# Two layer norms taken chunk by chunk on ScalarE and the VectorE, and the last two experts run by halves of the tokens

## The chip, the cores and the metric

One Trainium2 chip, eight NeuronCores, all running the same program on their own data: each core takes 512 of the 4 x 1024 tokens. Nothing is exchanged between cores. The metric is the device time in microseconds of the slowest core. Engines are named as in the profile: PE is the TensorE, ACT is ScalarE, DVE is the VectorE, POOL is GpSimd, SP is the engine that issues the DMAs here.

## What is computed

```python
x = layernorm(x + mixer(x))          # no gain or shift; eps 1e-5; over the 128 channels
x = layernorm(x + experts(x))

def mixer(x):                         # 128 channels in, 192 inside
    u, z = split(x @ W_in.T)
    u = silu(depthwise_conv3(u) + b)
    dt = softplus(u @ dt_w.T + dt_b)
    e = exp(A * dt)
    y = cumsum(u * dt * e, over the tokens) * e + u * Dp
    return (y * silu(z)) @ W_out.T

def experts(x):                       # 8 experts, top 2 by softmax score, and one shared expert
    c = top-2 softmax weights of x @ gate.T, zero elsewhere
    return sum_k c_k * ((silu(x@W1_k + B1_k) * (x@W3_k + B3_k)) @ W2_k + B2_k) + shared(x)
```

All nine experts are computed for all tokens; the products of the experts are taken as three float32r products of high and low parts (`mm3`).

## The kernel before

The 512 tokens of a core are four chunks of 128 (`NCH`), or two halves of 256 (`HALF`). The order on every engine is written out by hand at the end of each engine's function, and each cross-engine dependence is a semaphore.

The part around the first norm. PE adds the last contribution of the mixer, `project_y_a(i)`, for the two chunks of half `i`. The result lies token-major in PSUM (128 tokens as partitions, 128 channels and 8 gate scores as columns), two chunks in one bank: `psA` holds chunks 0 and 1, `psZA` chunks 2 and 3. `center` is I - 1/128 and is folded into all weights that lead to this sum, so its mean over the channels is zero already. The DVE takes the statistics (`x1_stats`, `x1_mean_var`), ACT makes 1/sqrt(var + eps) as exp(-0.5 ln(.)) (`x1_inv_std`), the DVE normalises (`norm_x1`), PE transposes the result to channel-major (`turn_x1`) and ACT (`high_x1`) and the DVE (`low_x1`) split it into high and low parts, with which the first expert begins (`first_expert_high`). Between `project_y_a(1)` and `turn_x1(0)` PE runs eight products of zeros (`keep_warm`), each of which is two records in the trace.

Then PE runs the experts: `expert_1(k)` is the first layer of expert k, ACT applies the silu, the DVE multiplies (`expert_gate`, `expert_weigh`), ACT makes the high part (`split_h`) and the DVE or POOL the low part (`low_h`), and `expert_2(k)` adds the second layer of both halves to `ps_sum`. The last second layers come in the order 3, 4, 5, 6, 8, 7.

The end. `add_x1(i)` on the DVE adds the residual to half `i` (tile `fin`, channel-major), `turn_sum(i)` on PE transposes it back, the DVE takes the statistics of four chunks and means and variances (`sum_stats`, `sum_mean_var`), ACT takes the inverse deviation, the DVE normalises all four chunks, and SP stores each half when its two chunks are ready. The DVE's order is

```python
            for i in range(2):
                add_x1(i)
            for i in range(2):
                for c in (2 * i, 2 * i + 1):
                    sum_stats(c)
                sum_mean_var(i)
            for i in range(2):
                norm_sum(i)
```

Of the kernel before, what the change touches and what calls it, by code (L numbers as in the profile page):

```python
# [41 lines left out]
def build(nc, lead_1, lead_2, w_z, w_dt, w_out_gate, w13, w2, b2, out):  # L42
# [14 lines left out]
    with ExitStack() as ctx:  # L57
# [6 lines left out]
        def sem(name):  # L64
# [46 lines left out]
        stats, mv, rstd = sb("stats", [P, NCH, 6]), sb("mv", [P, NCH, 2]), sb("rstd", [P, NCH])  # L111
# [15 lines left out]
        stats2, mv2, rstd2 = sb("stats2", [P, NCH, 6]), sb("mv2", [P, NCH, 2]), sb("rstd2", [P, NCH])  # L127
# [4 lines left out]
        psZA, psZC = psum("psZA", [P, T]), psum("psZC", [P, T])  # L132
# [4 lines left out]
        ps_carry = psZC[:, T - 1:T]  # L137

        ps_out = tuple(bank[:, 0:2 * DS].rearrange("p (c n) -> p c n", c=2) for bank in (psA, psZA))
        ps_turn = psC[:, 0:HALF], psZC[:, 0:HALF]  # L140
        ps_fold_gate, ps_fold = psZC[:, 0:NE], psZC[:, NE:NE + 2 * DS].rearrange("p (t n) -> p t n", t=2)
        ps_weights = psDF
        ps_sum, ps_fin = (psDC[:, 0:HALF], psC[:, 0:HALF]), (psDF[:, 0:HALF], psDO[:, 0:HALF])
        ps_c = (psZA[:], psA[:, 0:T])

        bank_of = [0, 1, 2, 3] + [1 - k % 2 for k in range(4, NX)]
        g_banks, u_banks = (psDF, psDO, psDC, psZA[:]), (psA[:, T:2 * T], psZC[:], psA[:, 0:T], psC[:])
        ps_g, ps_u = [g_banks[b] for b in bank_of], [u_banks[b] for b in bank_of]

# [28 lines left out]
        x1_sums_done, x1_mean_ready, x1_rstd_ready = (sem(n) for n in (  # L178
            "x1_sums_done", "x1_mean_ready", "x1_rstd_ready"))
        x1_log_ready, fin_log_ready = sem("x1_log_ready"), sem("fin_log_ready")  # L180
        x1_ready, x1_turned, x1_high, x1_copied, x1_low = (sem(n) for n in (
            "x1_ready", "x1_turned", "x1_high", "x1_copied", "x1_low"))
# [10 lines left out]
        fin_mean_ready, fin_rstd_ready, out_ready, stored = (sem(n) for n in (  # L193
            "fin_mean_ready", "fin_rstd_ready", "out_ready", "stored"))
# [16 lines left out]
        def _(sp):  # L211
# [11 lines left out]
            for i in range(2):  # L223
                sp.wait_ge(out_ready, 2 * i + 2)
                sp.dma_start(o_chunks[i], o_tm[:, 2 * i:2 * i + 2]).then_inc(stored, 16)
# [3 lines left out]
        def _(pe):  # L229
# [6 lines left out]
            def keep_warm(dst, n):  # L236

                for _ in range(n):
                    pe.matmul(dst[:, 0:P], nothing, nothing, start=True, stop=True)  # L239

# [25 lines left out]
            def project_own():  # L266
# [3 lines left out]
                project(psZA[:], wz_sb[:, IN_ZA], x_own).then_inc(z_projected, 1)  # L270
# [132 lines left out]
            def expert_1(k):  # L403

                pe.wait_ge(w13_low, k // GROUP + 1)
                if k == 2:
                    pe.wait_ge(scores_scaled, 1)
# [710 lines left out]
```

## Time and profile before

| | us |
|---|---|
| median of 3 runs | 57.25 (57.19 to 57.39) |
| the profiled execution, its own time | 57.01 |
| its span on the slowest core (core 4) | 55.0 |
| spans of the eight cores | 54.5 to 55.0 |
| granted clock, mean of each core | 0.97 to 0.99 |
| PE busy, of the span | 49.2 (90%) |
| DVE busy | 39.0 (71%) |
| ACT busy | 34.4 (63%) |
| POOL busy | 25.0 (45%) |

The span runs from the first to the last instruction of core 4; the time of the execution is 2.0 us longer, for what lies around it. The profiled execution is 0.24 us under the median of the runs. Times in rows are microseconds from the start of the span. A matmul's end is modelled.

### The profile page before, as it was taken

The numbers are of one execution on the slowest core, as the hardware profiler recorded it, in microseconds if no ns is written. First come the engines' busy times: TensorE is split into PE (matmuls) and PEld (weight loads), VectorE is DVE, ScalarE is ACT, GpSimd is POOL, SyncE is SP. The second block draws the span as 40 slices with busy tenths as digits, with TensorE's granted clock in tenths as the row PEclk, the third lists the DMA queues.
The fourth block names the chain that finished last, engine by engine and source line by source line (L and its number), as shares of the span: only waits on it lengthen the run. The fifth ranks groups of instructions, "written<-read, shape, count | busy, mean of one in ns | idle before, by whom it ended". The sixth has DMA issues, their size and how long they took to land.

```text
span 55.0 us, 919 instructions; the slowest of 8 cores (54.5 to 55.0 us)
## 1 busy us (share of the span) xinstructions
PE 49.2 (90%) x300; PEld 38.4 (70%) x300; DVE 39.0 (71%) x98; ACT 34.4 (63%) x60; POOL 25.0 (45%) x40
## 2 busy tenths in 40 slices
PE   4999999999999999999999999999999999995000
PEld 4994372242579999999698888887889989972000
DVE  0000569999368599989888989295999699838930
ACT  4400387989979999405489976629890887910600
POOL 6988940594000369999980000007919538000000
PEclk9999999999999999999999999999999999999995
DMA  0499798995000000000000000000000000000033
GB/s 0 80 327 229 192 266 249 304 285 212 5 0 12 0 0 0 0 6 0 0 0 0 0 0 0 0 0 6 0 0 12 0 0 0 0 0 0 0 95 95
DMA packets 1988, 3.27 MB, mean 59 GB/s; under 512 B 192, under 2 KB 1216, under 8 KB 1984
## 3 DMA queue, kind: packets, MB, share of 16 engines
q1 hardware_dynamic: 1984, 3.22, 20.7%
q8 instruction: 2, 0.03, 0.2%
q14 instruction: 2, 0.02, 0.1%
HBM read 2.95 MB, written 0.26 MB: 59 GB/s over the span
## 4 chain that ended last, share of the span: by engine, by line
PE 79%; DVE 11%; ACT 3%; issue 1%; DVEq 1%; ACTq 0%
PE psD L239 10%; PE psC L239 7%; PE psD L234 5%; PE psD L233 5%; PE psD L232 5%; PE psD L276 4%; DVE conv L680 3%; PE psA L242 3%; DVE conv L665 3%; PE psD L281 2%; PE psA L330 2%; PE psC L232 2%; PE psC L234 2%; PE psC L233 2%; PE psA L326 2%; PE psD L292 2%
## 5 line engine op out<-in xcount | busy, mean ns | idle before, releaser
L1043 POOL TENSOR_TENSOR h_l<-conv,h_h 128x512 fp32r<-128x512 f32 x2 | 2.6, 1307 | 8.8 <-ACT h_h L599 8.8
L239 PE MATMUL psD<-const-float32-0.0 128*128 128x128 f32 x32 | 5.7, 352 | 0.8 <-PEq L1111 0.8
L592 ACT ACTIVATE s_act<-psD,lead 128x512 f32<-128x512 f32 x8 | 5.4, 685 | 1.0 <-PE psD L234 0.5
L239 PEld LDWEIGHTS psD<-const-float32-0.0 128*128 128x128 f32 x32 | 5.4, 261 | 0.7 <-issue 0.7
L893 DVE CAST pick_r<-pick 128x1024 fp32r<-128x1024 f32 x1 | 0.8, 755 | 6.1 <-POOL pick L983 6.1
L239 PE MATMUL psC<-const-float32-0.0 128*128 128x128 f32 x32 | 4.7, 282 | 0.0
L504 ACT ACTIVATE conv<-psA,lead 128x512 f32<-128x512 f32 x2 | 1.5, 768 | 4.4 <-PE psA L242 4.4
L239 PEld LDWEIGHTS psC<-const-float32-0.0 128*128 128x128 f32 x32 | 4.0, 191 | 0.1
L1027 POOL TENSOR_TENSOR w_l<-w_raw,w_h 128x768 fp32r<-128x768 f32 x2 | 3.6, 1806 | 0.0
L1043 POOL TENSOR_TENSOR h_l<-term,h_h 128x512 fp32r<-128x512 f32 x2 | 2.6, 1300 | 1.9 <-ACT h_h L599 1.9
L1004 POOL TENSOR_TENSOR decayed_z_c<-ae,sz_c 128x256 f32<-128x256 f32 x1 | 0.7, 727 | 5.9 <-ACT ae L537 5.9
L276 PE MATMUL psD<-xconv,wdt_sb 128*128 128x512 f32 x6 | 3.4, 645 | 0.0
L665 DVE SCALAR_TENSOR_TENSOR conv<-psA,lead,conv 128x511 f32<-128x511 f32 (+1 forms) x4 | 3.0, 748 | 0.5 <-ACT conv L504 0.5
L242 PE MATMUL psA<-lead 128*128 128x512 f32 x4 | 2.9, 822 | 0.0
L599 ACT ACTIVATE h_h<-conv 128x512 fp32r<-128x512 f32 x3 | 1.9, 628 | 1.5 <-DVE conv L863 1.5
L232 PE MATMUL psD<-x1h,w_h 128*128 128x512 f32 x7 | 2.8, 406 | 0.0
L233 PE MATMUL psD<-x1h,w_l 128*128 128x512 f32 x7 | 2.8, 395 | 0.0
L234 PE MATMUL psD<-x1l,w_h 128*128 128x512 f32 x7 | 2.8, 395 | 0.0
L599 ACT ACTIVATE h_h<-term 128x512 fp32r<-128x512 f32 x3 | 1.9, 630 | 1.3 <-DVE term L863 1.3
L701 DVE TENSOR_TENSOR psD<-dt,xconv 128x512 f32<-128x512 f32 x3 | 2.0, 695 | 0.9 <-ACT dt L529 0.9
L232 PE MATMUL psD<-h_h,w_h 128*128 128x256 f32 x9 | 2.5, 281 | 0.0
L232 PE MATMUL psC<-h_h,w_h 128*128 128x256 f32 x9 | 2.5, 280 | 0.0
(230 smaller groups left out, 159.4 us busy)
## 6 DMA issues: line engine op xcount, KB each, us to landing
w_raw<-w_dram SPq DMA_DIRECT2D x3, 384.0 KB, 9.3
w_raw<-w_dram SPq DMA_DIRECT2D x1, 576.0 KB, 8.8
lead<-lead_dram SPq DMA_DIRECT2D x1, 352.0 KB, 3.7
lead<-lead_dram SPq DMA_DIRECT2D x1, 288.5 KB, 4.2
out_dram<-o_tm SPq DMA_DIRECT2D x2, 128.0 KB, 1.9
wdt_sb<-w_dt_dram SPq DMA_DIRECT2D x1, 224.0 KB, 4.9
wout_gate<-w_out_gate_dram SPq DMA_DIRECT2D x1, 132.0 KB, 5.8
wz_sb<-w_z_dram SPq DMA_DIRECT2D x1, 96.0 KB, 4.1
```

Of the source, the lines that this page charges most:

```text
L232: pe.matmul(dst, wh, mh, start=start, stop=False)
L233: pe.matmul(dst, wl, mh, start=False, stop=False)
L234: return pe.matmul(dst, wh, ml, start=False, stop=stop)
L239: pe.matmul(dst[:, 0:P], nothing, nothing, start=True, stop=True)
L242: return pe.matmul(dst, weights, x, start=True, stop=True)
L276: return pe.matmul(dst, wdt_sb[:, cols], xconv[:, u], start=start, stop=stop)
L592: act.activation(s_act[:, k % 2], ps_g[k], ACT.Silu, bias=b13[:, 0, k:k + 1]).then_inc(g_silu_done, 1)
L599: act.activation(h_h[:, k], h[k], ACT.Copy).then_inc(hidden_high[k], 1)
L665: dve.scalar_tensor_tensor(out=conv[:, u, at], in0=src, scalar=const(u, w), in1=conv[:, u, at], op0=ALU.mult, op1=ALU.add).then_inc(convol ...
L701: dve.tensor_tensor(ps_dt[u], dt[:, u], xconv[:, u], ALU.mult).then_inc(dt_weighed[u], 1)
L1027: pool.tensor_tensor(group(w13_l, g), group(w13_raw, g), group(w13_h, g).bitcast(F32), ALU.subtract).then_inc(w13_low, 1)
L1043: pool.tensor_tensor(h_l[:, k], h[k], h_h[:, k].bitcast(F32), ALU.subtract).then_inc(hidden_low[k], 1)
```

## The change

Five things are done together.

1. PSUM. `psZA` and `psZC` become one tensor `psZ` of two banks, and `ps_out` has each chunk in a bank of its own. The fold of the output weights and the carry move to `psC`; the banks of the first layers are dealt anew; the sums go to `psZC` and `psA`. The zero products that run while `ps_out` is in use add zero to it (`keep_warm_adding_zero`), in the same number as before.
2. First norm. ACT squares chunk 1 with a sum over the row (`square_x1`; the sum of squares over 128 is the variance, as the mean is zero); the DVE takes the statistics of chunks 0, 2 and 3. Both engines normalise, with a product alone and no subtraction: ACT chunks 1, 0 and 3, the DVE chunk 2. `project_y_a`, the statistics and the turns signal by chunk. The eight zero products ahead of `turn_x1(0)` become three, and one stands between the two turns.
3. `psC`, where `turn_x1(0)` puts its result, is now also the bank of expert 1's first product (`ps_g[1]`), so `expert_1(1)` waits for `copy_x1(0)` ahead of it.
4. The last two second layers, of experts 8 and 7, run by halves: 8 and 7 for half 0, then 8 and 7 for half 1.
5. Second norm. `turn_sum` multiplies by `center` in place of the identity, so the turned sum has mean zero, each chunk in a bank of its own and with a signal of its own. ACT squares chunks 0 and 1, the DVE takes the statistics of 2 and 3; the DVE normalises chunks 0, 1 and 2, ACT chunk 3.

The core of the diff:

```diff
+        ps_out = tuple(bank[:, c * T:c * T + DS] for bank in (psA, psZ) for c in range(2))
+        ps_fin = [ps[:, 0:P] for ps in (ps_g[7], ps_u[7], ps_g[8], ps_u[8])]
...
             def turn_sum(i):
+
                 pe.wait_ge(fin_ready, i + 1)
                 for c in (2 * i, 2 * i + 1):
-                    last = pe.transpose(ps_fin[i][:, c % 2 * P:(c % 2 + 1) * P], fin[:, c * P:(c + 1) * P], ident[:])
-                last.then_inc(fin_turned, 1)
+                    pe.matmul(ps_fin[c], fin[:, c * P:(c + 1) * P], center[:, 0:P],
+                              start=True, stop=True).then_inc(fin_turned, 1)
...
-            keep_warm(psDF, 8)
+            keep_warm(psDF, 3)
             turn_x1(0)
+            keep_warm(psDF, 1)
             turn_x1(1)
...
-            for k in (3, 4, 5, 6, 8, LAST):
+            for k in (3, 4, 5, 6):
                 expert_2(k)
+            for i in range(2):
+                expert_2(8, (i,))
+                expert_2(LAST, (i,))
...
+            def square_x1():
+
+                act.wait_ge(out_projected, 2)
+                act.activation(squares[:, 0], ps_out[1][:, 0:P], ACT.Square, scale=P ** -0.5,
+                               accum_out=mean_var[:, 0, 2:3]).then_inc(x1_squared, 1)
...
+            def norm_x1(c):
+                act.wait_ge(x1_rstd_ready, c // 2 + 1)
+                act.activation(r[:, c], ps_out[c][:, 0:P], ACT.Copy, scale=rstd[:, c:c + 1]).then_inc(x1_ready[c], 1)
+
+            def square_sum(c):
+                act.wait_ge(fin_turned, c + 1)
+                act.activation(squares[:, c + 1], ps_fin[c], ACT.Square, scale=P ** -0.5,
+                               accum_out=var2[:, c:c + 1]).then_inc(fin_squared, 1)
...
+            square_x1()
             x1_inv_std(0)
+            norm_x1(1)
+            norm_x1(0)
             x1_inv_std(1)
+            norm_x1(3)
             high_x1(0)
...
             act.preload_act_table_set("natural_log_exp_and_others")
+            square_sum(0)
+            square_sum(1)
             sum_inv_std(0)
             sum_inv_std(1)
+            norm_sum(3)
```

ACT around the first norm, before: the logarithm and the exponential of each half (`log_var`, `rstd`), and then the high parts of the turned tile (`x1h`).

```order
L569 ACTIVATE log_var<-mv,eps 128x2 [waits x1_mean_ready]
L571 ACTIVATE rstd<-log_var 128x2 [waits x1_log_ready]
L569 ACTIVATE log_var<-mv,eps 128x2 [waits x1_mean_ready]
L571 ACTIVATE rstd<-log_var 128x2 [waits x1_log_ready]
L558 ACTIVATE x1h<-psC 128x256 [waits x1_turned]
L558 ACTIVATE x1h<-psZC 128x256 [waits x1_turned]
```

The same place after:

```order
L585 ACTIVATE squares,mean_var<-psA 128x128 [waits out_projected]
L594 ACTIVATE log_var<-mean_var,eps 128x2 [waits x1_squared,x1_var_ready]
L596 ACTIVATE rstd<-log_var 128x2 [waits x1_log_ready]
L600 ACTIVATE r<-psA,rstd 128x128 [waits x1_rstd_ready] x2
L594 ACTIVATE log_var<-mean_var,eps 128x2 [waits x1_var_ready]
L596 ACTIVATE rstd<-log_var 128x2 [waits x1_log_ready]
L600 ACTIVATE r<-psZ,rstd 128x128 [waits x1_rstd_ready]
L574 ACTIVATE x1h<-psC 128x256 [waits x1_turned]
L574 ACTIVATE x1h<-psD 128x256 [waits x1_turned]
```

The square, two normalisations between the two pairs, and a third ahead of the first `x1h` have been put into ACT's queue.

PE at the end, before: `w2` is the second layer's weights, `psD` and `psC` the sums of half 0 and half 1, the last rows the transposes.

```order
L232 MATMUL psC<-h_h,w2_h 128x256
L233 MATMUL psC<-h_h,w2_l 128x256
L234 MATMUL psC<-h_l,w2_h 128x256
L232 MATMUL psD<-h_h,w2_h 128x256 [waits hidden_low7,w2_low]
L233 MATMUL psD<-h_h,w2_l 128x256
L234 MATMUL psD<-h_l,w2_h 128x256
L232 MATMUL psC<-h_h,w2_h 128x256
L233 MATMUL psC<-h_h,w2_l 128x256
L234 MATMUL psC<-h_l,w2_h 128x256
L439 MATMUL psD<-ident,fin 128x128 [waits fin_ready]
L439 MATMUL psD<-ident,fin 128x128
L439 MATMUL psD<-ident,fin 128x128 [waits fin_ready]
```

The same place after, with the sums in `psZ` (half 0) and `psA` (half 1):

```order
L240 MATMUL psZ<-h_h,w2_h 128x256 [waits hidden_low7,w2_low]
L241 MATMUL psZ<-h_h,w2_l 128x256
L242 MATMUL psZ<-h_l,w2_h 128x256
L240 MATMUL psA<-h_h,w2_h 128x256 [waits hidden_low8,w2_low]
L241 MATMUL psA<-h_h,w2_l 128x256
L242 MATMUL psA<-h_l,w2_h 128x256
L240 MATMUL psA<-h_h,w2_h 128x256 [waits hidden_low7,w2_low]
L241 MATMUL psA<-h_h,w2_l 128x256
L242 MATMUL psA<-h_l,w2_h 128x256
L451 MATMUL psD<-center,fin 128x128 [waits fin_ready]
L451 MATMUL psD<-center,fin 128x128
L451 MATMUL psC<-center,fin 128x128 [waits fin_ready]
```

The three products of expert 7 for half 0 stand three places earlier, ahead of the three of expert 8 for half 1, and with them the wait for expert 7's low part.

The DVE at the end, before, from the residual of the second half on:

```order
L873 TENSOR_TENSOR fin<-psC,x1T 128x256 [waits layer_2_done]
L878 BN_STATS stats<-psD 128x6 [waits fin_turned] x2
L883 BN_AGGR mv<-stats 128x2 [waits fin_sums_done]
L883 BN_AGGR mv<-stats 128x2
L878 BN_STATS stats<-psD 128x6 [waits fin_turned] x2
L883 BN_AGGR mv<-stats 128x2 [waits fin_sums_done]
L883 BN_AGGR mv<-stats 128x2
L889 TENSOR_SCALAR o_tm<-psD,mv,rstd 128x128 [waits fin_rstd_ready]
L889 TENSOR_SCALAR o_tm<-psD,mv,rstd 128x128
L889 TENSOR_SCALAR o_tm<-psD,mv,rstd 128x128 [waits fin_rstd_ready]
L889 TENSOR_SCALAR o_tm<-psD,mv,rstd 128x128
```

The same place after:

```order
L921 TENSOR_TENSOR fin<-psA,x1T 128x256 [waits layer_2_done]
L926 BN_STATS stats<-psC 128x6 [waits fin_turned]
L926 BN_STATS stats<-psD 128x6 [waits fin_turned]
L929 BN_AGGR mean_var<-stats 128x2 [waits fin_sums_done]
L929 BN_AGGR mean_var<-stats 128x2
L934 TENSOR_SCALAR o_tm<-psD,rstd 128x128 [waits fin_rstd_ready] x2
L934 TENSOR_SCALAR o_tm<-psC,rstd 128x128 [waits fin_rstd_ready]
```

Two of four statistics, two of four means and variances and one of four normalisations are gone from the DVE's queue, and the statistics that remain are those of the second half.

## Rows read from the trace of the kernel before

**Rows 1.** First norm, timeline: start us, us, engine, line, out<-in, count, idle before.

```profile
23.58 0.73 PE L326 MATMUL psA<-wout,y_a 128*128 128x136 f32 x4
24.35 0.50 DVE L769 BATCH_NORM_STATS2 stats<-psA 128x6 f32<-128x128 f32 x2
...
24.85 1.95 PE L239 MATMUL psD<-const-float32-0.0 128*128 128x128 f32 x16
24.88 0.25 DVE L775 BATCH_NORM_AGGREGATE mv<-stats 128x2 f32<-128x6 f32 x2
...
25.16 0.30 ACT L569 ACTIVATE log_var<-mv,eps 128x2 f32<-128x2 f32 x1 [2.55 <-DVE mv L775]
...
25.75 0.71 DVE L781 TENSOR_SCALAR r<-psA,mv,rstd 128x128 f32<-128x128 f32 x2
...
26.43 0.73 DVE L781 TENSOR_SCALAR r<-psZA,mv,rstd 128x128 f32<-128x128 f32 x2
...
26.63 0.38 PE L369 MATMUL psC<-ident,r 128*128 128x128 f32 x2
...
27.05 0.38 ACT L558 ACTIVATE x1h<-psC 128x256 fp32r<-128x256 f32 x1 [0.66 <-PE psC L369]
...
27.58 0.36 PE L394 MATMUL psD<-x1h,w_h 128*128 128x256 f32 x1
```

**Rows 2.** Stages: window, length, busy (x instructions) of PE, PEld, DVE, ACT, POOL, clock.

```profile
27.60:36.00 8.40, 8.40 (x45) 7.18 (x46) 6.68 (x25) 6.53 (x11) 1.10 (x2) 1.00 0.00 0
...
45.00:49.00 4.00, 4.00 (x36) 4.00 (x35) 2.85 (x5) 2.93 (x4) 1.31 (x1) 1.00 0.00 0
```

**Rows 3.** The last experts and the residual, timeline of PE and DVE.

```profile
46.42 1.52 DVE L867 TENSOR_TENSOR h_l<-dt,h_h 128x512 fp32r<-128x512 f32 x2
...
48.12 0.28 PE L232 MATMUL psC<-h_h,w_h 128*128 128x256 f32 x1
...
48.71 0.28 PE L234 MATMUL psD<-h_l,w_h 128*128 128x256 f32 x1
...
49.03 0.42 DVE L873 TENSOR_TENSOR fin<-psD,x1T 128x256 f32<-128x256 f32 x1 [1.08 <-PE psD L234]
...
49.38 0.42 DVE L873 TENSOR_TENSOR fin<-psC,x1T 128x256 f32<-128x256 f32 x1
```

**Rows 4.** Second norm and the stores, timeline.

```profile
49.51 0.79 PE L439 MATMUL psD<-ident,fin 128*128 128x128 f32 x4 [0.16 <-DVE fin L873]
...
49.98 0.50 DVE L878 BATCH_NORM_STATS2 stats<-psD 128x6 f32<-128x128 f32 x2 [0.18 <-PE psD L439]
...
50.68 0.46 DVE L878 BATCH_NORM_STATS2 stats<-psD 128x6 f32<-128x128 f32 x2
...
51.36 1.39 DVE L889 TENSOR_SCALAR o_tm<-psD,mv,rstd 128x128 f32<-128x128 f32 x4
...
52.12 1.06 SPq L225 DMA_DIRECT2D out_dram<-o_tm  x2
```

**Rows 5.** ACT by shape: line, op, forms, count, busy us, mean ns, idle before.

```profile
L592 ACT ACTIVATE s_act<-psD,lead 128x512 f32<-128x512 f32 x8 | 5.4, 685 | 1.0 <-PE psD L234 0.5 <-DVE conv L856 0.3
...
L586 ACT ACTIVATE cT<-psD 128x512 fp32r<-128x512 f32 x1 | 0.6, 597 | 0.5 <-PE psD L377 0.5
...
L553 ACT ACTIVATE b_hl<-b_raw 128x128 fp32r<-128x128 f32 x1 | 0.3, 297 | 0.0
```

**Rows 6.** Two silus one behind the other, and a sum read out on DVE; timeline.

```profile
30.50 1.26 ACT L592 ACTIVATE s_act<-psD,lead 128x512 f32<-128x512 f32 x2
...
18.85 0.14 DVE L714 DVE_READ_ACCUMULATOR psD<-psD,lead,ae 128x1 f32 x1
```

**Rows 7.** PE's first zero products (timeline); the last stretch of the span (window).

```profile
0.78 3.75 PE L239 MATMUL psD<-const-float32-0.0 128*128 128x128 f32 x16 [0.78 <-PEq L1111]
...
53.50:55.00 1.50, 0.00 (x0) 0.00 (x0) 0.00 (x0) 0.00 (x0) 0.00 (x0) 0.55 0.30 89
```

More of the change, by code:

```diff
@@ L239, in keep_warm, with keep_warm_adding_zero @@
                     pe.matmul(dst[:, 0:P], nothing, nothing, start=True, stop=True)
+            def keep_warm_adding_zero(n):
+                for _ in range(n):
+                    pe.matmul(ps_out[3][:, 0:P], nothing, nothing, start=False, stop=False)
             def project(dst, weights, x):
@@ L325, in project_out_a @@
             def project_out_a(src, c, stop):
-                return pe.matmul(ps_out[c // 2][:, c % 2], src[:, c * P:(c + 1) * P], wout[:, 0], start=False, stop=stop)
+                return pe.matmul(ps_out[c], src[:, c * P:(c + 1) * P], wout[:, 0], start=False, stop=stop)
             def project_out_c(src, c, stop):
                 rows = ROWS[c // 2]
-                return pe.matmul(ps_out[c // 2][:, c % 2], src[rows, c % 2 * P:(c % 2 + 1) * P], wout[rows, 1],
+                return pe.matmul(ps_out[c], src[rows, c % 2 * P:(c % 2 + 1) * P], wout[rows, 1],
                                  start=False, stop=stop)
@@ L335, in project_input @@
                 for c in range(NCH):
-                    pe.matmul(ps_out[c // 2][:, c % 2], x_own[:, c * P:(c + 1) * P], center[:],
-                              start=(c % 2 == 0), stop=False)
+                    pe.matmul(ps_out[c], x_own[:, c * P:(c + 1) * P], center[:], start=True, stop=False)
             def project_skip():
@@ L419, in expert_1, with expert_2 @@
                 mm3(ps_u[k], w13_h[:, k, 1], w13_l[:, k, 1], x1h[:], x1l[:]).then_inc(u_ready, 1)
-            def expert_2(k):
+            def expert_2(k, halves=(0, 1)):
                 pe.wait_ge(w2_low, k // GROUP + 1)
                 pe.wait_ge(hidden_low[k], 1)
-                for i in range(2):
+                for i in halves:
                     at = slice(i * HALF, (i + 1) * HALF)
@@ L577, in sum_inv_std, with norm_sum @@
                 act.wait_ge(fin_log_ready, i + 1)
                 act.activation(rstd2[:, at], log_var2[:, at], ACT.Exp, scale=-0.5).then_inc(fin_rstd_ready, 1)
+            def norm_sum(c):
+                act.wait_ge(fin_rstd_ready, c // 2 + 1)
+                act.activation(o_tm[:, c], ps_fin[c], ACT.Copy, scale=rstd2[:, c:c + 1]).then_inc(out_ready[c // 2], 1)
             def exp_scores():
@@ L949, in _ @@
             low_h(7)
-            for i in range(2):
-                add_x1(i)
-            for i in range(2):
-                for c in (2 * i, 2 * i + 1):
-                    sum_stats(c)
-                sum_mean_var(i)
-            for i in range(2):
-                norm_sum(i)
+            add_x1(0)
+            add_x1(1)
+            sum_var()
+            norm_sum(0)
+            norm_sum(1)
+            norm_sum(2)
         @block.gpsimd
```

149 lines of the change are left out of this document (77 added, 72 removed).

## The prediction

> **What bounds the kernel now.** I first read the windows by stage, to see who is full where. From 27.6 us to 49.0 us PE is busy without a gap, at a granted clock of 1.00 [rows 2]: there nothing but PE's own list of products sets the time, and the change leaves that list as long as it was. So what the change can win lies ahead of it and behind it, and I read the timeline of both places, and the chain of waits from 49 us on.
>
> Ahead of it lies the first norm [rows 1]. The last product into the sum of chunks 0 and 1 ends at 23.58 + 0.73 = 24.31; the DVE takes two statistics (24.35), two variances (24.88), ACT the logarithm (25.16) and the exponential, the DVE normalises (25.75, 26.43, two chunks each, the last ready at 27.16). PE's eight zero products, 16 records in 1.95 us from 24.85, keep it in front of the turns until about 26.6. Then come the turn (26.63), the high part on ACT (27.05) and the first expert product (27.58). The DVE works through almost all of it. The last of chunk 3 being ready at 27.16, the first expert product follows 0.42 us later; and it follows 0.53 us after the start of the first `x1h`.
>
> Behind it lies a chain that is again mostly the DVE's [rows 3, 4]: residual at 49.03 and 49.38, transposes to 49.51 + 0.79 = 50.30, statistics of half 0 (49.98) and only then, behind the variances of half 0, of half 1 (50.68), four normalisations from 51.36 to 52.75, two stores. The second store is issued 0.04 us later, at 52.79: the two issues end at 52.12 + 1.06 = 53.18 and each has 0.39 us. From its issue on nothing is changed.
>
> **First norm after the change.** ACT has been idle, so the square of chunk 1 starts at 24.35. ACT's 128x128 copy took 0.297 us [rows 5]. That the sum must be read out is seen in no row of ACT; the DVE's reading of a sum took 0.14 us [rows 6]. I bound it by nothing (it hides behind the next instruction) and by 0.30 (as much as another 128x128 instruction), and take 0.14, the row of the same operation. The logarithm starts at 24.35 + 0.29 + 0.14 + 0.04 = 24.82. The DVE's half, one statistic and one variance, would let it go at about 24.7 to 24.85, so neither is long ahead of the other. From the start of the logarithm to the first normalisation took 0.59 us [rows 1]: 25.41. A normalisation on ACT reads one scale per partition. With such an operand a 128x512 silu took 685 ns where the 128x512 copy took 597 [rows 5], so 0.09 us for it; 0.297 + 0.09 is 0.385 us. Two silus in a row took 1.26 for 2 x 0.685, so neighbours overlap by 0.11 us [rows 6]. Chunks 1 and 0 take 0.66 us, to 26.07; the second logarithm starts at 25.96 (its variance was ready by then, as the statistics of chunks 2 and 3 no longer queue behind anything); chunk 3 is normalised 0.59 us later, from 26.55 to 26.94, while the DVE does chunk 2; and the first `x1h`, whose turn was done at about 26.5, starts on ACT at 26.83. That is 0.22 us before the 27.05 of now. By the 0.53 us of [rows 1] the first expert product starts at 27.36; by chunk 3 being ready at 26.94 plus 0.42 us, at 27.36 as well. So **0.2 us** are won, where the saving of the DVE alone would have been larger: ACT is the new bound of this stage. The ends: with the sum read out for nothing, 0.3 us; with 0.30 us for it and no overlap between neighbours on ACT, nothing.
>
> By the Trainium skill (ScalarE: Activation LUTs, What ACT_TABLE_LOAD costs) an ACTIVATE takes 186 ns plus 0.833 ns an element, each per-partition operand 93 ns more, and neighbours overlap by 93 ns. That is 386 ns for the normalisation and leaves the sum as it is. The rows agree (597 against 613 ns for the copy).
>
> The fewer zero products cost nothing in themselves: PE waits for chunk 0 from about 25.6 to 26.1 and again for chunk 3. The new wait of `expert_1(1)` is for a copy of 0.38 us that ACT makes from about 27.75, and PE reaches it 1.4 us after its first product, at 28.8: hidden by 0.6 us. If that cover went, all of PE's list would wait. The moved fold, carry and banks change no count; the zero products into `ps_out` are as many as before; POOL's work and the loads are untouched and not on this path.
>
> **PE's list in between** moves forward as a whole. What feeds it late (the low parts of experts 8 and 7 on the DVE) hangs on PE's products of expert 8, and so moves with it.
>
> **The last two experts by halves.** Expert 7 for half 0 now starts where the second half of expert 8 started, at 48.12, three products or 0.35 us sooner. Its low part was ready at 46.42 + 1.52 = 47.94 [rows 3]: 0.18 us of slack to the product, and its weight load goes about 0.1 us ahead, so some 0.05 us. I cost the wait at nothing, up to 0.1 us. Half 0 is complete 0.35 us sooner and its residual starts at 48.68 instead of 49.03; half 1 as before, residual from 49.38 to 49.80.
>
> **The product with center.** A transpose is one record in the trace, a plain fp32 product two (eight zero products are 16 records), each 1.95/16, about 0.11 us apart. Chunks 0 and 1 run right behind the last expert product (48.71 + 0.35 = 49.06, so from 49.18), chunk 0 done at about 49.58, chunk 1 at 49.80. Chunks 2 and 3 wait for the residual at 49.80 and end 0.19 us later than the transposes did, at 50.3 and 50.49.
>
> **Second norm after the change.** ACT squares chunks 0 and 1 (49.62 to about 50.5, sums included) and has their deviations at about 51.05. The DVE now begins with chunk 2 at 50.31 and is done with both statistics at 50.82 (a pair took 0.50), with the variances at 50.82 + 0.03 + 0.25 = 51.10. Now this is what comes last: logarithm at 51.14, 0.59 us to the normalisation of chunks 2 (DVE) and 3 (ACT) at 51.73, 0.40 us for it, 52.13. Meanwhile the DVE has done chunks 0 and 1, 51.10 + 0.71 = 51.81, first store issued at 51.85 and SP free at 52.24; the second at about 52.26 instead of 52.79. **0.5 us** are won. The ends: 0.6 if SP issues the second without a pause and the chain runs 0.05 us tighter; 0.3 if expert 7 waits 0.1 us and ACT, held by the sums, hands on the second deviation 0.1 us late.
>
> **The sum.** 0.2 + 0.53 is 0.73 us. The profiled execution took 57.01 us: 56.28. It lay 0.24 us under the median of the runs: 56.5 us against 57.25, 1.3% faster.
>
> **Rivals.**
> - *ScalarE eats the first gain.* The first norm puts six instructions on ACT in a row where two pairs with a wait stood. For it: by my own sum ACT already ends last. Against it: the DVE's 1.44 us of normalisation are cut to 0.4 us. Then only the end pays: 57.25 - 0.5 = 56.75, and with the lower end there, 56.95. The Trainium skill speaks for this rival (Advanced Engine Details and Errata, The Read-Write Bubble): on ScalarE and the VectorE the memory latency is exposed between instructions, and small tiles pay it each time. By the rows too a 128-wide copy costs half of a 512-wide one.
> - *It doesn't do what it says:* the end does not shorten, since statistics of half 1 still wait for the residual at 49.80 and the plain products are slower by 0.2 us. For it: nothing of half 1 arrives earlier. Against it: from 50.30 the second half stood 0.38 us in the DVE's queue, and four normalisations in a row become two side by side. Then 57.25 - 0.2 = 57.05, or with the first gain gone too, 57.2.
> - *The clock falls* (slower). In the stage from 25.5 to 27.4 us PE runs 4 zero products and 4 transposes where it was busy all but 0.2 us. In the last 1.5 us of the span, behind idle PE, the granted clock is 0.55, so a share of them at the lower level of 1.2 GHz; and at the start 16 zero records took 3.75 us, 0.234 us each, twice the 0.12 us of later [rows 7, 1]. If this happens and PE starts the experts at that pace, each microsecond costs half of itself. It decides from 1.5 us on; a stretch of the 3.75 us of those zero products would cost 1.9 us: 58.4 us. Against it: two waits of under 0.5 us each are short, and PE does some work between them.
>
> **Chances.** Forecast 0.66 (56.2 to 56.8 on its own), ScalarE eats the first gain 0.15, the end does not shorten 0.10, the clock falls 0.07, another loss 0.02. A difference of 0.3% (0.17 us) is about what a measurement of this kernel can tell from none. Faster takes the first two and half of the third: 0.85. Same takes 0.06, slower 0.09. The range: below, the ends 0.3 and 0.6 give 56.35, and a tighter chain 56.1; above, it reaches to the end that does not shorten, 57.1.
>
> **What would show it.** The first expert product at about 27.36 with no gap in PE from there to the last expert product; the read of ACT's sum near 0.14 us; the normalisation on ACT 0.385 us; 0.35 us between the residual of half 0 and what it was, relative to PE's last product; two records for each turn; the second store 0.5 us closer to the last expert product than the 52.79 - 49.06 = 3.73 us of before. I am wrong if PE's products run at 0.23 us for 128 columns after 27 us, if PE waits for expert 7's low part by more than 0.1 us, or if ACT's sums take 0.3 us.

## The result, and the profile after

The changed kernel takes 56.64 us in the median of 6 runs (56.56 to 56.94), the kernel before in the same session 57.30 (57.19 to 57.42, 6 runs): ratio 0.989, 95% interval 0.987 to 0.992, so 1.1% faster. 56.5 us had been forecast, in a range of 56.1 to 57.1. The profiled execution took 56.64 us, with a span of 54.6 us on its slowest core, core 7 (spans of the eight: 53.6 to 54.6).

First the page of the changed kernel: busy time by engine, the granted clock of PE in 40 slices, and the engines' shares of the chain that ended last.

```profile
PE 49.1 (90%) x296; PEld 38.2 (70%) x296; DVE 36.4 (67%) x88; ACT 36.4 (67%) x70; POOL 25.0 (46%) x40
...
PEclk9999999999999999999999999999999999999999
...
PE 70%; DVE 8%; ACT 8%; DMA 7%; issue 2%; ACTq 0%; DVEq 0%
```

The DVE has given up 2.6 us and ACT has taken on 2.0; they are level now. PE's granted clock is 0.9 or more in every slice, and 0.998 in the mean of this core.

The timeline of the first norm, core 7 (start us, us, engine, line, out<-in, count, idle time before and what ended it). It answers to [rows 1]; that core was 0.43 us later with its first `y_a` product (24.01 us), the last contribution of the mixer, than core 4 of before (23.58), so only distances compare.

```profile
24.01 0.73 PE L339 MATMUL psA<-wout,y_a 128*128 128x136 f32 x4
...
24.57 0.29 DVE L820 BATCH_NORM_STATS2 stats<-psA 128x6 f32<-128x128 f32 x1
...
24.78 0.28 ACT L585 ACTIVATE squares<-psA 128x128 f32<-128x128 f32 x1 [1.74 <-PE psA L339]
...
24.95 0.19 ACT L585 ACTIVATION_READ_ACCUMULATOR squares<-psA 128x1 f32 x1
...
25.24 0.29 ACT L594 ACTIVATE log_var<-mean_var,eps 128x2 f32<-128x2 f32 x1
...
25.80 0.63 ACT L600 ACTIVATE r<-psA,rstd 128x128 f32<-128x128 f32 x2
25.81 0.25 DVE L823 BATCH_NORM_AGGREGATE mean_var<-stats 128x2 f32<-128x6 f32 x2
26.32 0.29 ACT L594 ACTIVATE log_var<-mean_var,eps 128x2 f32<-128x2 f32 x1
...
26.57 0.41 PE L380 MATMUL psC<-ident,r 128*128 128x128 f32 x2 [0.46 <-ACT r L600]
...
26.88 0.37 ACT L600 ACTIVATE r<-psZ,rstd 128x128 f32<-128x128 f32 x1
...
27.14 0.38 ACT L574 ACTIVATE x1h<-psC 128x256 fp32r<-128x256 f32 x1
...
27.66 0.36 PE L405 MATMUL psD<-x1h,w_h 128*128 128x256 f32 x1
```

The reader is to see ACT at work from 24.78 to 27.52, with no gap above 0.10 us, while the DVE's variances at 25.81 are ready 0.26 us before the logarithm at 26.32 takes them. From the first `y_a` product to the first expert product it is 27.66 - 24.01 = 3.65 us; it was 27.58 - 23.58 = 4.00 [rows 1]. All of the 0.35 us lie ahead of the first logarithm: it comes 25.24 - 24.01 = 1.23 us after the first `y_a` product and came 25.16 - 23.58 = 1.58 us after it, and from there to the first expert product it is 2.42 us in both.

The end, same core, same columns; it answers to [rows 3, 4].

```profile
46.52 1.52 DVE L915 TENSOR_TENSOR h_l<-dt,h_h 128x512 fp32r<-128x512 f32 x2
...
48.20 0.34 PE L240 MATMUL psZ<-h_h,w_h 128*128 128x256 f32 x1
...
48.38 0.28 PE L241 MATMUL psZ<-h_h,w_l 128*128 128x256 f32 x1
...
48.81 0.42 DVE L921 TENSOR_TENSOR fin<-psZ,x1T 128x256 f32<-128x256 f32 x1 [0.77 <-PE psZ L242]
...
49.20 0.28 PE L242 MATMUL psA<-h_l,w_h 128*128 128x256 f32 x1
...
49.32 0.68 PE L451 MATMUL psD<-center,fin 128*128 128x128 f32 x4
49.52 0.42 DVE L921 TENSOR_TENSOR fin<-psA,x1T 128x256 f32<-128x256 f32 x1 [0.28 <-PE psA L242]
...
50.00 0.49 PE L451 MATMUL psC<-center,fin 128*128 128x128 f32 x2
...
50.52 0.30 DVE L926 BATCH_NORM_STATS2 stats<-psC 128x6 f32<-128x128 f32 x1 [0.58 <-PE psC L451]
50.75 0.30 DVE L926 BATCH_NORM_STATS2 stats<-psD 128x6 f32<-128x128 f32 x1
...
51.08 0.25 DVE L929 BATCH_NORM_AGGREGATE mean_var<-stats 128x2 f32<-128x6 f32 x2
...
51.24 0.58 DVE L934 TENSOR_SCALAR o_tm<-psD,rstd 128x128 f32<-128x128 f32 x2
...
51.36 0.29 ACT L613 ACTIVATE log_var<-mean_var,eps 128x2 f32<-128x2 f32 x1 [0.36 <-DVE mean_var L929]
...
51.85 0.91 SPq L233 DMA_DIRECT2D out_dram<-o_tm  x2
51.92 0.37 ACT L620 ACTIVATE o_tm<-psD,rstd 128x128 f32<-128x128 f32 x1
```

Statistics, variances, logarithm and normalisation of half 1 now follow each other almost without a gap (51.05 to 51.08, 51.33 to 51.36): the DVE no longer has anything ahead of chunk 2, but idles 0.58 us until its product is there. The two store issues end at 51.85 + 0.91 = 52.76, that is 3.56 us after the start of the last expert product (49.20); before it was 53.18 - 49.06 = 4.12 [rows 4]. The second issue by itself takes 0.44 us, so it starts at 52.32, 0.03 us after the normalisation of chunk 3 has ended (51.92 + 0.37 = 52.29).

**Stages of all the kernels.** From timelines like these I took, on each of the eight cores of each profiled kernel: the first norm (first `y_a` product to first expert product), the experts (from there to the start of the last expert product), the end (from there to the end of both store issues), and what remains to the end of the span. The first norm and the end agree between the eight cores of a kernel to 0.03 us and the experts to 0.09; the tail does not, so it is a mean. Times are medians of whole executions; the experiments were taken in several sessions, in which the kernel before had 57.22 to 57.32 us, so whole times compare by the ratio to it, which is not exactly that of the medians. One execution each of e2, e6 and e11 was slow (58.67, 58.39 and 57.90 us) and is left out of the ratios; the last two are the profiled ones, in which one core began its first norm some 2 us late, with stages as long as on the others.

| kernel | first norm | experts | end | mean tail | median us | ratio (95%) |
|---|---|---|---|---|---|---|
| before | 4.00 | 21.49 | 4.10 | 1.85 | 57.30 | 1 |
| changed | 3.65 | 21.55 | 3.56 | 1.97 | 56.64 | 0.989 (0.987 to 0.992) |
| e1_end_only | 3.99 | 21.46 | 3.56 | 2.07 | 56.85 | 0.993 (0.991 to 0.996) |
| e2_first_only | 3.65 | 21.49 | 4.10 | 1.95 | 56.97 | 0.997 (0.994 to 1.000) |
| e3_banks_only | 4.00 | 21.48 | 4.10 | 1.94 | 57.26 | 1.001 (0.998 to 1.003) |
| e4_whole_experts | 3.65 | 21.50 | 3.73 | 2.12 | 56.67 | 0.989 (0.987 to 0.992) |
| e5_eight_zeros | 4.00 | 21.55 | 3.56 | 2.09 | 56.86 | 0.992 (0.989 to 0.995) |
| e6_no_zeros | 3.65 | 21.54 | 3.56 | 1.93 | 56.75 | 0.988 (0.985 to 0.991) |
| e7_second_square | 3.91 | 21.46 | 3.56 | 2.03 | 56.69 | 0.989 (0.987 to 0.992) |
| e8_turn_identity | 3.65 | 21.54 | 3.38 | 1.91 | 56.21 | 0.984 (0.980 to 0.987) |
| e9_split_add | 3.65 | 21.54 | 3.43 | 2.04 | 56.39 | 0.984 (0.981 to 0.988) |
| e10_dve_chunk0 | 3.43 | 21.55 | 3.56 | 2.05 | 56.33 | 0.984 (0.981 to 0.987) |
| e11_both | 3.43 | 21.55 | 3.43 | 1.99 | 56.13 | 0.980 (0.977 to 0.983) |
| e12_stores_held | 3.65 | 21.54 | 4.02 | 2.13 | 57.05 | 0.997 (0.994 to 0.999) |

The stages give the change 0.35 - 0.06 + 0.54 = 0.83 us, the runs 0.66. The experiments ask where each term comes from, and where the rest went.

### The profile page after: what moved, and what is told of

Same layout as the page of the kernel before. It is cut to its first block, busy times and chain, and to the rows that moved or that the text cites. A ratio compares the mean times of both kernels' runs of the same rounds, so it can differ in the third digit from the quotient of the medians.

```text
span 54.6 us, 915 instructions; the slowest of 8 cores (53.6 to 54.6 us)
## 1 busy us (share of the span) xinstructions
PE 49.1 (90%) x296; PEld 38.2 (70%) x296; DVE 36.4 (67%) x88; ACT 36.4 (67%) x70; POOL 25.0 (46%) x40
## 4 chain that ended last, share of the span: by engine, by line
PE 70%; DVE 8%; ACT 8%; DMA 7%; issue 2%; ACTq 0%; DVEq 0%
DMA lead<-lead_dram 7%; PE psZ L252 6%; PE psD L289 4%; PE psA L255 4%; PE psD L242 3%; PE psD L241 3%; PE psD L240 3%; DVE conv L729 3%; PE psZ L240 3%; PE psZ L242 3%; PE psA L241 3%; PE psA L240 3%; PE psA L242 3%; PE psZ L241 3%; DVE conv L714 3%; PE psD L294 2%
## 5 line engine op out<-in xcount | busy, mean ns | idle before, releaser
L247 PE MATMUL psD<-const-float32-0.0 128*128 128x128 f32 x24 | 5.0, 377 | 0.8 <-PEq L1150 0.8
L247 PEld LDWEIGHTS psD<-const-float32-0.0 128*128 128x128 f32 x24 | 4.5, 284 | 0.7 <-issue 0.7
L252 PE MATMUL psZ<-const-float32-0.0 128*128 128x128 f32 x28 | 4.0, 280 | 0.0
L252 PEld LDWEIGHTS psZ<-const-float32-0.0 128*128 128x128 f32 x28 | 3.4, 190 | 0.1
L634 ACT ACTIVATE s_act<-psC,lead 128x512 f32<-128x512 f32 x4 | 2.8, 688 | 0.7 <-PE psC L242 0.5
L904 DVE SCALAR_TENSOR_TENSOR term<-psD,lead,s_act 128x512 f32<-128x512 f32 x2 | 1.5, 750 | 1.7 <-ACT s_act L634 1.7
L240 PE MATMUL psZ<-h_h,w_h 128*128 128x256 f32 x9 | 2.6, 286 | 0.0
```

Of the source, the lines that this page charges most:

```text
L240: pe.matmul(dst, wh, mh, start=start, stop=False)
L252: pe.matmul(ps_out[3][:, 0:P], nothing, nothing, start=False, stop=False)
L634: act.activation(s_act[:, k % 2], ps_g[k], ACT.Silu, bias=b13[:, 0, k:k + 1]).then_inc(g_silu_done, 1)
```

## Experiments

**The parts alone.** Three kernels on the banks of the changed one.

e1 has the first norm of before (both engines' orders, eight zero products, subtraction on the DVE) with the new end:

```diff
-            keep_warm(psDF, 3)
+            keep_warm(psDF, 8)
             turn_x1(0)
-            keep_warm(psDF, 1)
...
-            square_x1()
...
-            norm_x1(1)
-            norm_x1(0)
...
-            norm_x1(3)
```

> The changed kernel with the first norm as it was (both statistics, variances and all four normalisations on the DVE, eight zero products ahead of the turns); banks, experts by halves and second norm stay changed. Theory A (the two ends add up, each with its own gain): first contribution of y to first expert product 4.00 us again instead of 3.65, last expert product to the end of the second store's issue 3.56 us as in the changed kernel; 57.3 - 0.5 = 56.8 us, ratio to the kernel before 0.991. Rival B (the first norm's gain is lost in the experts, the end gives all of it): 56.65 us, 0.989.

e2 has the new first norm with the end of before:

```diff
-            for k in (3, 4, 5, 6):
+            for k in (3, 4, 5, 6, 8, LAST):
                 expert_2(k)
-            for i in range(2):
-                expert_2(8, (i,))
-                expert_2(LAST, (i,))
...
-                    pe.matmul(ps_fin[c], fin[:, c * P:(c + 1) * P], center[:, 0:P],
-                              start=True, stop=True).then_inc(fin_turned, 1)
+                    last = pe.transpose(ps_fin[c], fin[:, c * P:(c + 1) * P], ident[:])
+                last.then_inc(fin_turned, 1)
```

> The changed kernel with the end as it was (experts 8 and 7 whole, transposes, statistics and normalisations all on the DVE, two chunks in a bank); banks of the rest and first norm stay changed. Theory A: 3.65 us for the first norm, 4.10 us from the last expert product to the end of the stores' issue, no wait for expert 7 (experts 21.49 us): 57.3 - 0.34 = 56.95 us, ratio 0.994. Rival B: the gain of the first norm is lost in the experts, 57.3 us, ratio 1.000.

e3 makes both steps back at once, and leaves of the change the banks alone, with `expert_1(1)` in the bank of the first turn.

> Both norms and the order of the experts as before; only the new dealing of PSUM banks, the zero products that add zero, and signals by chunk stay. Theory A (the stages gain 0.84 us by the trace and the whole only 0.66, because the inputs happened to arrive later on the slowest core): 57.3 us, ratio 1.000 within 0.003, all stages as before (4.00, 21.49, 4.10). Rival C (the banks themselves cost 0.2 us ahead of the first norm): 57.5 us, ratio 1.003 or more, first contribution of y later on all cores.

The banks cost nothing: 57.26 us, ratio 1.001, and each stage as before. The new first norm shortens its stage by 0.35 us, the new end its stage by 0.54 us, each the same alone as together. As whole times the two are 0.3% and 0.7%, together 1.0% against the 1.1% of the changed kernel. The first norm alone gives less in whole time (0.29% is 0.17 us) than its 0.35 us; its interval reaches to 0.33 us, and 0.10 us stand in the tail.

**The experts by halves.** e4 takes them back and keeps all else:

```diff
-            for k in (3, 4, 5, 6):
+            for k in (3, 4, 5, 6, 8, LAST):
                 expert_2(k)
-            for i in range(2):
-                expert_2(8, (i,))
-                expert_2(LAST, (i,))
...
-                dve.wait_ge(layer_2_done, 2 * NX - 2 + 2 * i)
+                dve.wait_ge(layer_2_done, 2 * NX - 1 + i)
```

> The changed kernel with experts 8 and 7 whole again. The residual of half 0 then starts 0.35 us later, but the residual of half 1 as now, and the turns of half 1 wait for it. Theory A: the turns of half 0 (4 passes, 0.45 us) push those of half 1 by 0.1 us, and the wait of 0.06 us for expert 7's low part goes: 56.64 + 0.04 = 56.7 us. Rival D (half 0 is what the end hangs on): the 0.35 us are lost, 56.95 us.

The end grew by 0.17 us (3.73) and the experts shrank by 0.05, as the wait for expert 7 went; 56.67 us, no change that can be told. The timeline of its end, core 6:

```profile
48.66 0.42 DVE L918 TENSOR_TENSOR fin<-psZ,x1T 128x256 f32<-128x256 f32 x1 [1.09 <-PE psZ L242]
48.70 0.28 PE L242 MATMUL psA<-h_l,w_h 128*128 128x256 f32 x1
49.01 0.42 DVE L918 TENSOR_TENSOR fin<-psA,x1T 128x256 f32<-128x256 f32 x1
49.14 0.71 PE L451 MATMUL psD<-center,fin 128*128 128x128 f32 x4 [0.16 <-DVE fin L918]
...
50.11 0.30 DVE L923 BATCH_NORM_STATS2 stats<-psC 128x6 f32<-128x128 f32 x1 [0.67 <-PE psC L451]
...
50.89 0.61 DVE L931 TENSOR_SCALAR o_tm<-psD,rstd 128x128 f32<-128x128 f32 x2
```

Half 0's residual ends late and four records of PE stand ahead of chunk 2's; but the statistics of chunk 2 come 1.41 us after the last product, against 50.52 - 49.20 = 1.32 in the changed kernel. The rest of the 0.17 us lies on the way of half 0: its squares start at 49.66, 0.96 us after the last product, against 0.61, and its two normalisations at 50.89, 2.19 us after it, against 51.24 - 49.20 = 2.04, and the first store behind them. So halves are worth a tenth of a microsecond here by the stages (0.17 - 0.05 = 0.12 us), as the residual of half 1 sets most of the end.

**The zero products.** e5 puts eight where three stand, e6 takes all out:

```diff
-            keep_warm(psDF, 3)
+            keep_warm(psDF, 8)
```

> The changed kernel with eight zero products ahead of the turns again instead of three. Theory A (PE's own zero products would be the bound of the first norm once the rest is faster): PE reaches the first turn 2.94 us after the first contribution of y instead of 2.53, the first expert product comes at 3.95 us instead of 3.65, 56.95 us. Rival B (the products are free as long as nothing waits for PE): 3.65 us and 56.64 us.

```diff
-            keep_warm(psDF, 3)
             turn_x1(0)
-            keep_warm(psDF, 1)
```

> The changed kernel with no zero products between the last contribution of y and the first expert product. Theory A (the clock holds over waits of this length): first norm 3.65 us, expert products of 128x512 every 0.23 us as now, 56.6 us. Rival C (the clock falls without them): expert products at half the pace for a stretch, the experts take 1 to 2 us longer than 21.54, 57.6 to 58.5 us.

Timeline of e5, core 0:

```profile
24.98 1.95 PE L247 MATMUL psD<-const-float32-0.0 128*128 128x128 f32 x16
...
25.51 0.62 ACT L600 ACTIVATE r<-psA,rstd 128x128 f32<-128x128 f32 x2
...
26.76 0.38 PE L380 MATMUL psC<-ident,r 128*128 128x128 f32 x2
```

The chunks are ready at 26.13, and PE gets to the turn at 26.76, behind its zeros. All 0.35 us of the first norm are lost (4.00). That the zeros became fewer is no side matter: with eight, the work moved to ACT would have brought nothing. Nor would fewer zeros alone have brought the gain. No run has them with the old norm, but the rows tell: before, the DVE had chunks 0 and 1 ready at 25.75 + 0.71 = 26.46, and the turn starts 0.14 us behind its input (26.43 to 26.57 after the change), so at 26.60 at the earliest, where it started at 26.63 [rows 1]. In the kernel before, the DVE and the zeros thus held the first turn up equally long, and both had to give way. Timeline of e6, core 1 (whose input came late), and two windows of it (window, length, busy us of PE, PEld, DVE, ACT, POOL, granted clock, DMA share, GB/s):

```profile
28.32 0.41 PE L380 MATMUL psC<-ident,r 128*128 128x128 f32 x2 [1.13 <-ACT r L598]
```

```profile
27.00:29.00 2.00, 0.59 (x4) 0.20 (x2) 1.29 (x6) 1.87 (x8) 2.00 (x2) 1.00 0.00 0
31.00:33.00 2.00, 2.00 (x11) 1.60 (x10) 1.69 (x12) 1.97 (x3) 0.00 (x0) 1.00 0.00 0
```

PE idles 1.13 us and is busy 0.59 us of two, and the clock granted then and after is 1.00. The experts took 21.54 us. The falling clock is refuted for this stretch even without any zero product.

**Is ACT the bound of the first norm?** e7 lets ACT square chunk 1 twice; nobody waits for the result of the first square, which stands ahead of the one that counts:

```diff
+            act.wait_ge(out_projected, 2)
+            act.activation(squares[:, 3], ps_out[1][:, 0:P], ACT.Square, scale=P ** -0.5,
+                           accum_out=spare[:, 0:1])
             square_x1()
```

> The changed kernel with one more square of chunk 1 with its sum on ACT, into a spare tile, ahead of the one that counts. Theory A (ACT is the bound of the first norm): the first logarithm comes 0.27 us later, which is what a square with the reading of its sum takes behind another (49.81 to 50.08 in the trace after), and so does the first expert product: first norm 3.92 us, 56.9 us. Rival D (the DVE or the turns are the bound): at most 0.1 us later, 56.7 us.

Its timeline, core 7:

```profile
24.53 0.28 ACT L670 ACTIVATE squares<-psA 128x128 f32<-128x128 f32 x1 [1.74 <-PE psA L339]
...
24.79 0.27 ACT L585 ACTIVATE squares<-psA 128x128 f32<-128x128 f32 x1
24.95 0.20 ACT L585 ACTIVATION_READ_ACCUMULATOR squares<-psA 128x1 f32 x1
...
25.25 0.29 ACT L594 ACTIVATE log_var<-mean_var,eps 128x2 f32<-128x2 f32 x1
```

The second square follows 0.26 us after the first, and the first norm grew by 0.26 us (3.91): one for one, so this stage hangs on ACT's square and not on the DVE's variance beside it. It also gives the price of a square with its sum read out. The experts took 0.08 us less, 21.46 us as in e1: PE did not wait for expert 7's low part in either, and PE's products of 512 columns stood 0.227 us apart where they stand 0.233 us apart in the changed kernel. What makes these two programs so is not shown, and it is no consequence of a longer first norm, as e5 with 4.00 us has 21.55. The whole time, 56.69 us, doesn't show the 0.18 us that are left; each of the two ratios is uncertain by 0.15 us to each side, so that it can't tell.

e10 does the opposite, and takes one of ACT's three normalisations to the DVE, which is idle there:

```diff
 # ACT
             norm_x1(1)
-            norm_x1(0)
 # DVE
             x1_var(1)
-            scale_scores(0)
+            norm_x1(0)
             norm_x1(2)
+            scale_scores(0)
             scale_scores(1)
```

> The changed kernel with chunk 0 of the first norm normalised on the DVE instead of ACT. Theory A (ACT's row of instructions is the bound of the first norm, while the DVE is idle from its variances on): chunk 0 is ready 0.1 us sooner, the second logarithm starts 0.24 us sooner, first norm 3.42 us instead of 3.65, 56.4 us. Rival G (the turns and the DVE's own order take it up, as the scores are now scaled behind two normalisations): 3.6 us, 56.6 us.

The stage took 3.43 us, 0.22 less, and the kernel 56.33 us (ratio 0.984). So ACT's row of instructions is the bound behind the logarithm too, and the split of the normalisations in the change was not the best one.

**The product with center, and the residual.** e8 turns by the identity and leaves out the subtraction of the mean, so it is no version to use and only gives a price:

```diff
-                    pe.matmul(ps_fin[c], fin[:, c * P:(c + 1) * P], center[:, 0:P],
-                              start=True, stop=True).then_inc(fin_turned, 1)
+                    pe.transpose(ps_fin[c], fin[:, c * P:(c + 1) * P], ident[:]).then_inc(fin_turned, 1)
```

> The changed kernel with the sum turned by a transpose with the identity in place of the product with I - 1/128; the mean of the sum is then not subtracted anywhere (left out). Theory A (the product costs what its second pass costs, and half 1 is what the end hangs on): turns of chunks 2 and 3 end 0.2 us sooner, statistics start with chunk 2 0.1 us and end 0.15 to 0.2 us sooner, last expert product to the end of the issues 3.38 us instead of 3.56; 56.5 us. Rival F (the second pass is hidden behind the statistics' own queue): 3.52 us or more, 56.6 us.

Its timeline, core 3:

```profile
49.19 0.42 DVE L920 TENSOR_TENSOR fin<-psA,x1T 128x256 f32<-128x256 f32 x1 [0.26 <-PE psA L242]
...
49.67 0.33 PE L451 MATMUL psC<-ident,fin 128*128 128x128 f32 x1 [0.24 <-DVE fin L920]
...
50.04 0.30 DVE L925 BATCH_NORM_STATS2 stats<-psC 128x6 f32<-128x128 f32 x1 [0.42 <-PE psC L451]
```

One record per chunk, and from the turn's start to the statistics 0.37 us where it was 50.52 - 50.00 = 0.52. The end is 3.38 us, 0.18 shorter. That is what the subtraction costs as a product.

e9 splits the residual of half 1, so that chunk 2 is turned while chunk 3 is still added:

```diff
-                pe.wait_ge(fin_ready, i + 1)
                 for c in (2 * i, 2 * i + 1):
+                    pe.wait_ge(fin_ready, max(c, 1))
...
+                for c in (2, 3):
+                    at = slice(c * P, (c + 1) * P)
+                    dve.tensor_tensor(fin[:, at], ps_sum[1][:, (c - 2) * P:(c - 1) * P], x1T[:, at],
+                                      ALU.add).then_inc(fin_ready, 1)
```

> The changed kernel with the residual of half 1 added in two instructions of 128 columns, each chunk turned as soon as its own is there. Theory A (the end hangs on half 1 alone: residual, turn, statistics): chunk 2 is turned 0.13 us sooner and the stores are issued 0.12 us sooner, last expert product to end of issues 3.44 us instead of 3.56; 56.5 us. Rival E (SP's issue of the first store, or the statistics of half 0, hold the second store): 3.56 us, 56.64 us.

The end took 3.43 us, 0.13 less; 56.39 us, ratio 0.984. Against the changed kernel the ratios give 0.27 us for e9, 0.29 for e10 and 0.33 for e8, somewhat more than the stages' 0.13, 0.22 and 0.18, where e2 and e7 gave somewhat less: the stages are the sharper measure.

**Where the rest went.** In e12 the first store waits for the second half, so that both are issued one behind the other at the end:

```diff
-                sp.wait_ge(out_ready[i], 2)
+                sp.wait_ge(out_ready[1 - i], 2)
```

> The changed kernel with the first store waiting for half 1 and the second for half 0, so that both are issued together, 0.39 us apart instead of 0.5 (and 0.67 before the change). The issues end 0.3 us later. Theory A (the nearer the two stores, the longer the second takes to land: 2.09 us in the mean of the eight cores after the change, 1.94 before): the last landing 2.2 us in the mean, 56.64 + 0.3 + 0.1 = 57.05 us. Rival I (the landing has nothing to do with the distance of the two): 2.0 to 2.1 us as in the other runs, 56.95 us.

The end grew by 0.46 us and the whole by 0.41. The slower of a core's two stores took 1.94 us to land in the mean of the eight cores of before, 2.09 in the changed kernel, 2.25 in e12; the mean tails are 1.85, 1.97 and 2.13. The two issues of e12 on core 0: shortest, median and longest in ns, start of the first and of the second.

```profile
L233 SPq DMA_DIRECT2D out_dram<-o_tm x2: 399/434/470, 51.8 to 52.3; - x2
```

I had meant e12 to bring the stores 0.39 us from each other. As both issues take 0.91 us (51.81 to 52.72) and the second 0.47, the second starts 0.44 us behind the first. Both were free to go, so this is the closest that SP issues them. In the changed kernel the second starts 0.47 us behind the first and takes 0.44; in the kernel before it is 0.67 and 0.39 [rows 4]. So in the changed kernel the normalisation of half 1 still lets the second store go, 0.03 us later than SP could. But in every kernel with the new end the two issues are over 0.91 or 0.92 us after the first began. It is therefore the first store, which stands behind the DVE's normalisation of chunks 0 and 1, that sets the length of this stage.

Theory A gave the time of e12 to the hundredth, but by a distance that did not come out, so that is no proof of it. What speaks for it: the two kernels with 0.44 us between the stores, e12 and e4, have the longest mean tails, 2.13 and 2.12. What speaks against it: the change of distance is only 0.03 us, and the kernels with 0.47 us scatter from 1.91 to 2.09, each by one profiled execution. The kernels with the old end have 1.85, 1.94 and 1.95. Some 0.1 us of the gain goes to stores that land later; by what is not settled.

**The best version.** e11 has the edits of e9 and e10.

> The changed kernel with both improvements: chunk 0 of the first norm on the DVE, and the residual of half 1 in two instructions. Theory A (the two ends add up): first norm 3.42 us, last expert product to end of issues 3.43 us, 56.64 - 0.23 - 0.13 = 56.3 us, ratio 0.983. Rival H (what the first norm gains is waited for again at expert 7's low part, 0.05 us, and in the landing of the stores, 0.1 us): 56.45 us.

56.13 us, ratio 0.980 (0.977 to 0.983): faster than both kernels. Timeline, core 0:

```profile
23.78 0.73 PE L339 MATMUL psA<-wout,y_a 128*128 128x136 f32 x4
...
25.57 0.37 ACT L600 ACTIVATE r<-psA,rstd 128x128 f32<-128x128 f32 x1
...
25.74 0.32 DVE L827 TENSOR_SCALAR r<-psA,rstd 128x128 f32<-128x128 f32 x1
25.86 0.29 ACT L594 ACTIVATE log_var<-mean_var,eps 128x2 f32<-128x2 f32 x1
...
27.21 0.36 PE L405 MATMUL psD<-x1h,w_h 128*128 128x256 f32 x1
...
49.07 0.49 DVE L925 TENSOR_TENSOR fin<-psA,x1T 128x128 f32<-128x128 f32 x2 [0.28 <-PE psA L242]
...
49.42 0.49 PE L451 MATMUL psC<-center,fin 128*128 128x128 f32 x2
...
49.94 0.30 DVE L931 BATCH_NORM_STATS2 stats<-psC 128x6 f32<-128x128 f32 x1 [0.38 <-PE psC L451]
```

The second logarithm follows the first normalisation by 0.29 us (25.57 to 25.86) where it followed by 0.52 (25.80 to 26.32), and the DVE is idle 0.38 us ahead of the statistics of chunk 2 where it was 0.58. From the start of the residual the statistics come after 0.87 us and not 1.00, so 0.13 us are won.

## Why the prediction held, step by step

- **The bound of the middle.** Held. PE is busy in every one of the 21.54 us between the first and the last expert product. They are 0.06 us longer than before, by the wait for expert 7 (below).
- **First norm, 0.2 us: right mechanism, wrong size.** 0.35 us were won (e2). ACT is the bound, as argued (e7, e10), but nearly each link on it was somewhat shorter than my sum. Counted from the first `y_a` product: logarithm 1.23 us after it (forecast 1.24), first normalisation 1.79 (1.83), second logarithm 2.31 (2.38), chunk 3's normalisation 2.87 (2.97), first `x1h` 3.13 (3.25), first expert product 3.65 (3.78). The largest pieces: twice 0.56 us and not 0.59 from a logarithm to a normalisation, and 0.52 and not 0.55 from the first normalisation on ACT, with the second behind it, to the next logarithm. I had taken the first lapse from the kernel before, and worked out the second with the overlap of two silus of 512 columns. What makes the first one 0.03 us shorter is not shown; it is not that it now ends on ACT, since the DVE's normalisation of chunk 2 starts at 26.88 too, 0.56 us after the same logarithm.
- **The read of ACT's sum, 0.14 us.** It is an instruction of its own of 0.19 us, which starts 0.17 us after the square, while that still runs. Square plus read hold ACT 0.26 us. From the square to the logarithm it was 0.46 us, forecast 0.47, and that is luck: the read was over 0.36 us after the start of the square (24.78 to 25.14) where I had 0.43, and the logarithm followed 0.10 us later where I had 0.04.
- **The normalisation on ACT, 0.385 us.** 0.37. The estimate of 386 ns from the figures of the Trainium skill (ScalarE: Activation LUTs, What ACT_TABLE_LOAD costs) is as near.
- **Fewer zeros cost nothing.** Held: without any zero product the stage is no different and the clock does not fall (e6). What the forecast did not see is that eight of them would have eaten the whole gain (e5); its own number for their end, 26.6, stood beside chunk 0 ready at 26.07.
- **The wait for expert 7, nothing up to 0.1 us.** 0.06: the product at 48.20 is 0.34 us long and the next starts at 48.38, 0.18 us on and not 0.12. Without it the experts are 0.05 us shorter (e4). That my 0.05 us of slack became a wait of 0.06 us is within the range that I gave.
- **The experts by halves and the residual.** The residual of half 0 starts 0.39 us ahead of the last product's start (48.81 against 49.20), where it was 0.03 ahead (49.03 against 49.06 [rows 3]): 0.36 us sooner, forecast 0.35. But it is worth only about 0.1 us by the stages, and nothing that the whole time can tell (e4: 56.67 against 56.64 us).
- **The product with center, 0.19 us later.** The statistics of chunk 2 start 0.15 us later and the stage ends 0.18 us later than with a transpose (e8), with two records for each chunk, as forecast. The distance of 1.95/16 is 0.12 us and not the 0.11 of the prediction; nothing hung on it.
- **The end, 0.53 us.** 0.54 (e1). Half 1 is normalised 3.09 us after the start of the last expert product (52.29), forecast 3.07, and lets the second store go at 3.12, forecast 3.20. The first store went at 2.65, forecast 2.79, as the DVE's two normalisations, now a product without a subtraction, take 0.58 us and not 0.71. What I had wrong is the issue itself: so near the first store it takes 0.44 us and not 0.39, and with it the first store decides when both issues are over, not the second.
- **The sum.** 0.73 forecast, 0.83 in the stages, 0.66 in the medians. The profiled execution was forecast at 56.28 and took 56.64, because the slowest core had its input late: the first `y_a` product, at 23.04 us on the cores with early input in both kernels, was at 24.01 on core 7, 0.43 us later than on core 4 of before. This draw differs from execution to execution. Between medians, some 0.1 us went into the later landing; the rest is within what the runs scatter. That the forecast of 0.73 us is so near the 0.66 of the medians is in part luck: the first norm brought 0.15 us more than I had, and the wait for expert 7 and the later landing, both of which I had put at nothing, took about as much.

Of the rivals: ScalarE did become the bound of the first norm, but did not eat the gain: from the first logarithm on, ACT's row takes as long as the DVE's did (2.42 us), and that logarithm comes 0.35 us sooner, as the two chunks are measured on two engines. By the Trainium skill (Advanced Engine Details and Errata, The Read-Write Bubble) the latency of the memories stands between one instruction and the next on these two engines, so that large tiles pay it less often. The trace agrees: the DVE's residual of 256 columns takes 0.42 us, and of 2 x 128 columns 0.49 us (e11's row at 49.07). Cutting in two costs 0.07 us, and PE still starts its turn 0.13 us sooner (0.35 us after the start of the residual, where it was 0.48). The end shortened, and the clock did not fall.

## What to carry to other kernels

Where one engine works through a norm in a row and another idles, share it by chunks, and then look which engine never pauses: here that was ACT at once, and giving back one of its normalisations brought another 0.22 us on top of the 0.35 us (e10). Filler work put in for a longer wait has to be cut when the wait is cut, or it becomes the bound (e5), and where it ends just as the other work does, cutting either alone brings next to nothing. In a chain that ends the kernel, find the last operand to come: work on the other half, however well moved ahead, is worth little (e4), while cutting the last operand itself in two paid (e9).

## What was unexpected of the hardware

- Reading out the sum of an activation is an instruction of 0.19 to 0.20 us on ACT that overlaps the square; a square with its sum costs ACT 0.26 us when followed by another.
- A plain fp32 product of 128 columns with the constant matrix costs 0.15 us more up to the statistics behind it, and 0.18 us more up to the end of the issues, than a transpose (e8).
- PE idle for 1.13 us of the first norm kept a granted clock of 1.00 (e6), while at the start of the program the zero products ran at half pace [rows 7].
- Two store issues of SP stood no nearer than 0.44 us to each other, and the nearer the second, the longer it lasted: 0.39 us at a distance of 0.67, 0.44 at 0.47 (changed kernel), 0.47 at 0.44 (e12).
- The 128 KB stores took 1.8 to 2.0 us to land (mean of a core's two) in the kernel before, 1.8 to 2.3 in the changed one.
